# Unused tiles of 32 to 192 bytes ahead of the operands of five float32r products

### Which function is being tuned?

```python
# layer 0, decay attention, 32 heads of 64
qkv = jax.nn.silu(hidden_states @ qkv_w.T)
...
aw = jnp.einsum('bhid,bhjd->bhij', qi, ki) * dd
inter = jnp.einsum('bhid,bhde->bhie', qi * qd_, state)
...
return gate * attn @ out_w.T
# layer 1, attention over shifted keys, 16 heads of 128 (projections wq, wk, wv, output wo)
...
# layer 1, gated feed-forward: w_gate_up is (2048, 256), w_proj is (256, 1024), both ternary
```

### What was edited?

Five unused tiles are allocated. `y_lead` (64 bytes per partition) moves `y_hi` and `y_lo`, which the decay attention's output product loads. `w_lead` (32 bytes) moves `w_hi` and `w_lo`, which the query and key projections of the shifted attention load, and all later tiles of that stage. `attnT_lead` (192 bytes) moves `attnT_hi` and `attnT_lo`, which that stage's output product loads, and the tiles behind them. `wguT_lead` (96 bytes) moves `wguT`, which the gate and up projections load, and everything allocated behind it, `wpT` among it. `h_lead` (64 bytes) moves `h_hi` and `h_lo`, which the last output product loads, and the tiles behind them. No instruction is added, removed or reordered.

```diff
@@ decay_attention
     gt = sb("gate", [P, 2, S])
+    sb("y_lead", [P, 16])
     yh = sb("y_hi", [P, S], F32R)
     yl = sb("y_lo", [P, S], F32R)
@@ shifted_attention
     bqm = sb("bq_mixed", [P, 1])
+    sb("w_lead", [P, 8])
     wh = sb("w_hi", [P, 2 * D], F32R)
     wl = sb("w_lo", [P, 2 * D], F32R)
...
     pT = sb("probsT", [P, 2 * T, P])
+    sb("attnT_lead", [P, 48])
     yh = sb("attnT_hi", [P, S], F32R)
     yl = sb("attnT_lo", [P, S], F32R)
@@ ffn1
     SLOTS = 3
+    sb("h_lead", [P, 16])
     hi = sb("h_hi", [P, SLOTS, S], F32R)
     lo = sb("h_lo", [P, SLOTS, S], F32R)
@@ build
         run((shifted_attention,))
+        sb("wguT_lead", [P, 24])
         g["wguT"] = sb("wguT", [P, KT, 2 * HID], F32R)
         g["wpT"] = sb("wpT", [P, HID // P, D], F32R)
```

### Where does the old version spend its time?

One profiled execution on the slowest core, in us unless ns is written; L12 is line 12 of the kernel. 1 busy time (PEld: TensorE's weight loads), 2 busy tenths in 40 slices (PEclk: granted clock), 3 DMA queues, 4 the chain that ended last, 5 costly groups with the idle time before them and its releaser, 6 DMA issues. The chain is left out here.

```text
span 1768.7 us, 38277 instructions
## 1 busy us (share of the span) xinstructions
PE 1649.2 (93%) x13186; PEld 1426.2 (81%) x13186; DVE 1124.5 (64%) x2920; ACT 751.9 (43%) x1617; POOL 732.5 (41%) x667
## 2 busy tenths in 40 slices
PE   4799999999999999968679999999999999997897
PEld 1599999999999999954558888888888888886686
DVE  4456666566566665574746666666666666667776
ACT  3343334343434344343524444444444444443654
POOL 2255555555555555652532222222222222227454
PEclk8799999999999999989889999999999999998898
DMA  4200000000000000020001111111111111110001
GB/s 159 113 21 20 19 19 19 19 19 19 19 19 19 19 19 19 4 67 1 20 19 44 44 43 43 43 43 43 43 43 43 43 43 43 43 32 19 0 13 36
DMA packets 41828, 60.20 MB, mean 34 GB/s; under 512 B 6025, under 2 KB 32429, under 8 KB 41521
## 3 DMA queue, kind: packets, MB, share of 16 engines
q1 hardware_dynamic: 41776, 59.54, 11.4%
HBM read 40.64 MB, written 2.10 MB: 24 GB/s over the span
## 5 line engine op out<-in xcount | busy, mean ns | idle before, releaser
L1944 POOL TENSOR_TENSOR c_v<-c_v_raw,c_wv_and_bv 128x512 f32<-128x512 f32 x64 | 81.1, 1267 | 485.7 <-ACT c_v_raw L1773 485.6
L1791 ACT ACTIVATE c_probs<-c_masked_scores,c_minus_max_scaled,rrms 128x256 f32<-128x256 f32 x256 | 151.0, 591 | 105.1 <-DVE c_minus_max_scaled L1894 105.1
L1880 DVE TENSOR_TENSOR c_attnT_lo<-c_ps,c_attnT_hi 128x512 fp32r<-128x512 f32 x64 | 44.3, 692 | 194.5 <-ACT c_attnT_hi L1807 194.5
L103 PE MATMUL a_ps<-a_w_hi,hTh 128*128 128x256 f32 x512 | 149.8, 293 | 8.3 <-POOL a_w_lo L718 8.3
L105 PE MATMUL a_ps<-a_w_hi,hTl 128*128 128x256 f32 x512 | 142.9, 279 | 0.0
L104 PE MATMUL a_ps<-a_w_lo,hTh 128*128 128x256 f32 x512 | 142.9, 279 | 0.0
L643 DVE TENSOR_TENSOR a_k<-a_ps,a_sig_kv 128x512 f32<-128x512 f32 x64 | 44.3, 692 | 148.4 <-ACT a_sig_kv L597 148.4
L597 ACT ACTIVATE a_sig_kv<-a_ps 128x512 f32<-128x512 f32 x128 | 76.6, 598 | 131.4 <-PE a_ps L105 131.4
L1681 PE MATMUL c_ps<-c_kT_wrapped,c_qT 128*64 128x256 f32 x1024 | 125.8, 388 | 1.4 <-DVE c_kT_wrapped L1847 1.4
L1669 PE MATMUL c_ps<-c_wv_and_bv,hTf 128*128 128x128 f32 x1024 | 126.2, 277 | 0.0
L1669 PEld LDWEIGHTS c_ps<-c_wv_and_bv,hTf 128*128 128x128 f32 x1024 | 120.8, 194 | 0.0
(11 more groups left out here) (344 smaller groups left out, 5059.7 us busy)
## 6 DMA issues: line engine op xcount, KB each, us to landing
w_landing<-in_w SPq DMA_DIRECT2D x16, 512.0 KB, 3.1
c_v_from_half<-c_v SPq DMA_DIRECT2D x64, 128.0 KB, 2.2
then_keys_norm_and_first<-in_w SPq DMA_DIRECT2D x16, 384.0 KB, 3.0
c_v_from_half<-c_v SPq DMA_DIRECT2D x64, 96.0 KB, 2.2
then_keys_norm_and_first<-in_wqk SPq DMA_DIRECT2D x2, 2056.0 KB, 9.9
BR<-in_wmod SPq DMA_DIRECT2D x2, 1536.0 KB, 9.7
then_keys_norm_and_first<-in_w_ffn SPq DMA_DIRECT2D x16, 192.0 KB, 2.4
wo_landing<-in_wo SPq DMA_DIRECT2D x16, 128.5 KB, 2.1
```

Source lines behind the costliest of these rows:

```text
L103: pe.matmul(out, lh, rh, start=start, stop=False)
L1791: act.activation(pr[:, t, :], Sm[:, t, :], ACT.Exp, bias=nmq[:, t:t + 1], scale=rr[:, 2, b * T + t:b * T + t + 1], accum_out=den[:, b % 2, ...
L1944: pool.tensor_tensor(v[:, b % 2], v0[:], bcast(wvb[:, D:D + P], 1, T), ALU.add).then_inc(s_v, 1)
```

### What were the times without the change?

| what | value |
|---|---|
| profiled execution, its own time | 1770.73 us |
| its span in the trace | 1768.7 us |
| mean granted clock of TensorE | 0.966 |
| TensorE matmul (PE) busy | 1649.2 us, 93% |
| TensorE weight load (PEld) busy | 1426.2 us, 81% |
| VectorE (DVE) busy | 1124.5 us, 64% |
| ScalarE (ACT) busy | 751.9 us, 43% |
| GpSimd (POOL) busy | 732.5 us, 41% |
| PE busy from 100 to 750 us (decay attention) | 650.00 us, clock 1.00 |
| PE busy from 850 to 1620 us (mostly shifted attention) | 736.69 us, clock 0.98 |
| four starts of the shifted attention's output product | from 1003.53 to 1004.01 us |

### Faster or slower?

The edit hardly moved the run time (-0.38%).

The changed kernel takes 1764.99 us (median of 7 executions, 1763.38 to 1767.14) beside 1771.01 us of the kernel before in the same comparison: a ratio of 0.9962, 95% interval [0.9953, 0.9972], so 6.0 us less. The profiled execution has a span of 1763.1 us at a mean granted clock of 0.966, that of before 1768.7 us at the same clock. Both traces have 121 us at the lower clock (a granted share of 0.50), so the clock doesn't make the difference.

What follows compares the result with a forecast made beforehand. TensorE was taken to bound the kernel where the change acts; terms of 4.6, 4.6, 1.9, 1.3 and 1.5 us made 13.9 us, less 1 us for waits, giving 1758 us, range 1746 to 1770 us.

Steps and rivals of the forecast that it cites:

- TensorE's start-to-start distance is what counts, and it bounds both attentions.: Both attentions: TensorE busy 650 us of the decay one, 736.69 of 770 around the shifted; only matmul start distances count.
- Placement is the cause.: Products of one form: 0.113 against 0.119 us per 256-column matmul, put down to distance between loaded and moved operands.
- The distances, by tile sizes.: Modulo 256: decay and feed-forward outputs go from 0 to 64, 512-column projections from 160 and 96 to 192, shifted output 0 to 192.
- Each output matmul gains 6 ns: 4.6 us for each attention's output.: Output products of both attentions: decay output 768 x 0.006 = 4.6 us, shifted output as much.
- The shifted projections: 1.9 us.: Shifted attention's 512-column projections: 768 x 0.0025 = 1.9 us gained, from 0.2325 us each towards 0.230.
- The feed-forward: 2.8 us.: Feed-forward: projections gain 256 x 0.005 = 1.3 us, its output 256 x 0.006 = 1.5 us.
- Waits take 1 us of the gain.: Both attentions: waits are rare, so nearly all the gain reaches the end, with 1 us taken off.
- The slower end, tiles not aimed at.: Value projection and probability transposes (1,536 matmuls): 0.006 us more each, 9.2 us, giving 1780 us; chance of slower 0.06.

Runs made afterwards that it cites:

- other distances: Changed kernel with decay output at distance 128, shifted output 0, shifted and feed-forward projections 0, feed-forward output 96: 1767.83 us, ratio 0.9981.
- signs turned: Changed kernel with the three output products at 192 in place of 64, shifted and feed-forward projections at 64 in place of 192: 1771.32 us, ratio 0.9999.

### Why was the prediction right in kind and twice too large?

The main cause of the gain: TensorE waits for next to nothing between 100 and 750 us, in the decay attention (busy 650.00 us of 650 before, 649.09 after), and seldom around the shifted one (736.69 of 770 us before, 737.39 after), each matmul of the products in question has a load of fresh weights (768 loads for 768 matmuls in the decay output, 13186 of each in a whole trace), and how far apart two matmuls start depends on the distance, told here modulo 256 bytes, between the operand being loaded and the one being moved (256 columns: 120 ns at 0, 113 in the long run at 64). The fillers moved three output products and two projections to better distances, and 6.0 us went, from 1771.01 to 1764.99 us. The filler ahead of `y_hi` alone, which moves the decay attention's output product from distance 0 to 64, gave 1767.63 us, half of it. A test on a product that the change had left alone shows the cause by itself: with the key and value projection of the decay attention put from distance 64 to 0 its matmuls went from 0.113 to 0.120 us and its sum from 184.9 to 192.4 us, and the kernel took 1776.60 us. Moving every tile by 32 bytes with all distances kept changed nothing: 1771.65 us against 1771.09.

With nothing changed but their distance a matmul of 256 columns starts every 113, 118 or 120 ns. What in the chip makes it so was not shown.

Point by point:

- *TensorE's start-to-start distance is what counts, and it bounds both attentions.* Right. Of a 5.6 us shorter span 2.4 us came in the decay attention and 3.0 in the shifted one.
- *Placement is the cause.* Right, by the three runs told at the start of this section.
- *The distances, by tile sizes.* The padding to 32 bytes, an assumption there, is what the built programs have (4 bytes at 173984, the next tile at 174016). The decay output (0 to 64) and both projections (160 and 96 to 192) were right. The shifted output was taken to go from 0 to 192; by the addresses it goes from 128 to 64 (`attnT_hi` less `wo_hi` is 29568 bytes before, 29760 after), and the tile sizes padded to 32 bytes say the same, so this was a slip in adding them. In a run that put this product at 192, 45 of 62 units ran at 118 ns, so the gain forecast for it would not have come where the argument put it. That it gained at all was luck. That the remainder modulo 256 is what counts was the author's assumption; it is shown at 128 alone.
- *Each output matmul gains 6 ns: 4.6 us for each attention's output.* This is the step that failed. The forecast took 113 ns from the middle of a long run of equal matmuls and laid it on all twelve matmuls of a short product. Measured, the decay output's starts lie 116, 119, 119, 123, 118 ns apart (medians) and only then 113: the first five gain nothing, and a unit's twelve matmuls take 1397 ns where they took 1434, 37 ns less and not 72. The term is 2.3 us. In the shifted attention the twelve take 1487 in place of 1519 ns, 2.0 us in all: there too the gain comes in the second half, from about 119 ns and not 120, and 14 of the 62 units stay at 118 ns to the end.
- *The pace is a matter of the product's own distance.* This lay unsaid under every term and is only half true. The shifted projections after the change take 2747 ns in 48 of 62 units and 2798 to 2804 ns in the other 14, with the same instructions and addresses modulo 256, and the 14 are exactly those whose output product, just ahead, stayed at 118 ns. With the decay attention's projections alone put to distance 0, its output product, still at 64, ran at 118 ns instead of ending at 113.
- *The shifted projections: 1.9 us.* Too small: 2.65 us. The forecast took 230 ns from the decay attention; the fast units here go 226, 229, 232 ns in turn, 229 on average.
- *The feed-forward: 2.8 us.* Not borne out. The starts come closer (eight projections in 1.83 us and eight outputs in 0.93 us, where 1.86 and 0.95 had been usual), but if all 32 units gained that, it would be 1.7 us, an estimate from these figures. The 235 ns that the forecast took for a projection came from one unit (six in 1.41 us, at a granted clock of 1.00); the usual unit had 233. The stage shortened by 1.2 us, with 5.6 us less at the lower clock, and its projections waited 8.3 us for VectorE's product where they had waited 7.5.
- *Waits take 1 us of the gain.* Near: 1.4 us came back in the shifted attention, in 14 units in which TensorE waits for VectorE's copy of the transposed probabilities and now arrives sooner.
- *The slower end, tiles not aimed at.* It did not come. The value projection and the probability transposes start every 112 and 109 ns before and after.

So 13.9 us less 1 were forecast and 6.0 measured: the two output terms are 4.9 us short, the feed-forward at least 1.6, and the waits 0.4; the shifted projections gave 0.8 and the query and gate projections of the decay attention, which had no term, 0.6 more; another 1.0 us went in the stages between the attentions, which the change doesn't touch. That makes 6.4 us; the other 0.4 was not assigned. The time lies inside the range, since that reached to 1770 us.

### What carries over to other kernels?

Where TensorE is saturated and each matmul loads fresh weights, compare start-to-start distances of products with the same shape; if they differ by some per cent, the relative placement of loaded and moved tiles is worth trying, and it costs a few bytes. Take the size of the gain from the whole product and its place in the stream, not from the steady pace of a long run: the short output products here gained next to nothing in their first five matmuls, and a product at the longer spacing was followed by another. Choose distances by trial for each product, since 0 was the worst at 256 columns, as good as the best for the shifted attention's projections of 512, and slower than 192 for those of the decay attention (where the product ahead had been slowed as well). Check the distances at the addresses of the built program: a sum of tile sizes that leaves out a few small tiles is off by 128 bytes here. And where executions of one kernel differ by 1 to 2 us with their granted clock, as here, compare executions at the same clock before believing a difference of this size.

### What did the runs show of the hardware?

- Steady start-to-start distances of float32r matmuls of 256 columns at a granted clock of 1.00, by distance of loaded to moved operand modulo 256: 120 ns at 0 (decay output before); a repeating 122, 120, 119, 115, 118 at 128 (decay output in the run with other distances); 118, in some units of the shifted attention 113, at 192 (signs turned); 113 or 118 at 64 (shifted output after). Of 512 columns: at 0, 227 in the second half of the shifted attention's twelve (other distances) but about 232 in the decay attention's six (its projections put to 0); 231 and 236 in turn at 64 (signs turned); 230 to 240 at 96 and 160 (before, and with every tile moved); at 192 either 226, 229, 232 in turn or 233 in the shifted attention, 228 to 235 in the decay attention's six (after).
- That the distance counts modulo 256 is shown at 128 alone: by the addresses it is 128 modulo 512 in one product (decay output, other distances) and 384 in another (shifted output before), and both run through 122, 120, 119, 115, 118 ns, within 2 ns. At 192 the two output products of the run with the signs turned lie at 192 and 448 modulo 512: all units of the first and 45 of 62 of the second run at 118 ns, the other 17 end at 113. At 0 and 64 every distance was the same modulo 512, so there a period of 512 was not tested.
- At distance 64 and 192 two paces exist side by side (113 and 118 ns; in 48 and 14 of 62 units of the shifted output at 64 after, in 17 and 45 at 192 with the signs turned), and a product can keep one for a whole unit or for several units. Which one it falls into changed with the distances of the products ahead of it (the decay output at 64 ends at 113 ns after, and runs at 118 with the projections ahead put to 0), and in the changed kernel the 14 output products of the shifted attention that stay at 118 ns are followed by exactly the 14 projections with the longer spacing (2798 to 2804 ns for twelve, the others about 2747).
- Moving all tiles by 32 bytes left the mean spacing of each of these products as it was, within 1 ns (for 62 units, decay output 88.88 and 88.92 us, shifted output 94.20 and 94.17, shifted projections 173.75 and 173.92).
- The time of one kernel was longer in executions with a lower granted clock: the kernel before took 1772.2 us on average at 0.964 (8 executions) and 1770.7 at 0.967 (6).
